# A transformer layer on eight cores: x loaded ahead of the weights, the first norms copied early, chunk 0 by halves

### What does this kernel compute?

```python
x = L0_attn_x                                  # (16, 512, 256) float32
x = x + 0.5 * _L0_ffn_ref(_layernorm(x), w_gate, w_up, w_down)
x = x + _L0_attn_ref(_layernorm(x), wq_w, wq_b, wk_w, wk_b, wv_w, wv_b)
x = x + 0.5 * _L0_ffn_ref(_layernorm(x), w_gate, w_up, w_down)

def _L0_ffn_ref(x, w_gate, w_up, w_down):      # hidden size 768, int32 weights times 1/127
    gate = jnp.einsum('bsd,hd->bsh', x, wg)
    up = jnp.einsum('bsd,hd->bsh', x, wu)
    h = jax.nn.silu(gate) * up
    return jnp.einsum('bsh,dh->bsd', h, wd)

def _L0_attn_ref(x, ...):                      # one head of 256, rotary positions, softmax
    q, k = _rope(q, cos, sin), _rope(k, cos, sin)
    scores = jnp.einsum('bqd,bkd->bqk', q, k) / jnp.sqrt(256.)
    return jnp.einsum('bqk,bkd->bqd', softmax(scores), v)
```

### What does the change do?

The queue of loads takes both halves of batch 0's x first, then the weights of chunks 0 and 1, and the halves of batch 1's x between the later weights. ScalarE's list has the first two `norm_hi` right behind the first weight conversion, and further conversions spread later. TensorE runs 28 warm-up transposes and 4 more between the two halves' turns; `norm 1 0` comes one chunk earlier. Chunk 0 takes the high products of gate and up of a half, then its low products, half by half. VectorE's list has a few steps in another order. The flag's branch has a hint, placed at the start of the program of each engine but SyncE.

```diff
@@ PLAN
-    norm 0 0, norm 0 1, chunk 0, chunk 1, chunk 2, norm 1 0, chunk 3, chunk 4, norm 1 1, chunk 5, chunk 6, down 0 0,
+    warm 28, norm 0 0, warm 4, norm 0 1, chunk 0, chunk 1, norm 1 0, chunk 2, chunk 3, chunk 4, norm 1 1, chunk 5, chunk 6, down 0 0,
@@ STEPS, scalar
-    gate_up_weight_hi 0, gate_up_weight_hi 1, gate_up_weight_hi 2, gate_up_weight_hi 3, norm_hi 0 0, norm_hi 0 1,
-    tanh 0, gate_up_weight_hi 4, tanh 1, hidden_hi 0, gate_up_weight_hi 5, down_weight_hi 0, tanh 2,
-    down_weight_hi 1, qkv_weight_hi 0, tanh 3, hidden_hi 1, down_weight_hi 2, tanh 4, norm_hi 1 0, hidden_hi 2,
+    gate_up_weight_hi 0, norm_hi 0 0, norm_hi 0 1, gate_up_weight_hi 1, tanh 0, gate_up_weight_hi 2, tanh 1,
+    hidden_hi 0, gate_up_weight_hi 3, norm_hi 1 0, tanh 2, hidden_hi 1, gate_up_weight_hi 4, tanh 3, hidden_hi 2,
+    gate_up_weight_hi 5, down_weight_hi 0, tanh 4, down_weight_hi 1, qkv_weight_hi 0, down_weight_hi 2,
@@ STEPS, vector
-    statistics 1 0, silu 0, hidden 0, normalise_early 1 0, silu 1, statistics 1 1, hidden 1, silu 2, hidden 2,
-    silu 3, normalise_early 1 1, hidden 3, silu 4, norm_lo 1 0, hidden 4, norm_lo 1 1, silu 5, hidden 5, silu 6,
+    statistics 1 0, silu 0, hidden 0, normalise_early 1 0, silu 1, hidden 1, statistics 1 1, silu 2, hidden 2,
+    norm_lo 1 0, silu 3, normalise_early 1 1, hidden 3, silu 4, hidden 4, norm_lo 1 1, silu 5, hidden 5, silu 6,
@@ both_runs
+            at_start = eng.mark_branch_hint_location()
             program(0)
...
-            with eng.If(wide > 0):
+            eng.br_lt(wide, 1, on_true=f"{name}_done", on_false=f"{name}_general").branch_hint(at_start)
+            with nc.body(f"{name}_general"):
...
+            nc.switch_bb(f"{name}_done")
@@ load_all
                 load_x(0, 0)
+                load_x(0, 1)
                 load_gate_up(0)
-                load_x(0, 1)
-                for h in range(1, CHUNKS):
-                    load_gate_up(h)
+                load_gate_up(1)
                 load_x(1, 0)
+                load_gate_up(2)
+                load_gate_up(3)
                 load_x(1, 1)
+                load_gate_up(4)
+                load_gate_up(5)
@@ chunk
+                    for halves in parts:
+                        tokens = tokens_of(halves)
+                        for w, ps, ready, taken in sides:
...
                             if h == 0 and w == GATE:
                                 wait(turned_hi, TURNS["norm", n, halves[-1]] + 1, len(TURNS))
+                            products(ps[m % 2][:, tokens], with_hi(h, w, n, tokens), last=False)
+                            if m > 0:
+                                with_lo(m, w, ps, ready, halves)
+                        if m == 0:
+
+                            for w, ps, ready, taken in sides:
+                                with_lo(m, w, ps, ready, halves)
@@ TensorE's program
+                def warm(count):
+                    for _ in range(count if run == 0 else 0):
+                        nc.tensor.transpose(gate_ps[1][:, 0:P], ident[:], ident[:])
...
-            for _ in range(WARM_UPS):
-                nc.tensor.transpose(gate_ps[1][:, 0:P], ident[:], ident[:])
-            both_runs(pe, program)
+            both_runs(pe, "tensor", program)
```

More of the change, by code:

```diff
@@ L192 @@
 NORMALISED_BY_VECTOR = [0, 1, 3]
-WARM_UPS = 22
 HALF_NORMS, SCORES = 2 * NORMS, BATCHES * TILES
@@ L306, in waits, with both_runs @@
             return wait, reuse
-        def both_runs(eng, program):
+        def both_runs(eng, name, program):
+            at_start = eng.mark_branch_hint_location()
             program(0)
@@ L434, in _ @@
             make_constants()
-            both_runs(pool, program)
+            both_runs(pool, "gpsimd", program)
         @block.scalar
@@ L542, in program @@
                         does[kind](*at)
-            both_runs(act, program)
+            both_runs(act, "scalar", program)
         @block.vector
@@ L694, in program @@
                         does[kind](*at)
-            both_runs(dve, program)
+            both_runs(dve, "vector", program)
         @block.tensor
@@ L728, in norm_turn, with with_hi, with_lo @@
                     last.then_inc(turned, 1)
+                def with_hi(h, w, n, tokens):
+                    return [(part[:, h, w, c], xt_hi[n % 3][:, c, tokens])
+                            for c in range(DC) for part in (gate_up_hi, gate_up_lo)[:ffn_passes - 1]]
+                def with_lo(m, w, ps, ready, halves):
+                    stream, h = stream_of(m), hidden_of(m)
+                    n, tokens = NORM_OF_STREAM[stream], tokens_of(halves)
+                    if h == 0 and w == GATE:
+                        wait(turned_lo, TURNS["norm", n, halves[-1]] + 1, len(TURNS))
+                    last = products(ps[m % 2][:, tokens], [(gate_up_hi[:, h, w, c], xt_lo[n % 3][:, c, tokens]) for c in range(DC)], first=False)
+                    if halves[-1] == halves_of(m)[-1]:
+                        last.then_inc(ready, 1)
                 def chunk(m):
@@ L736, in chunk @@
                         pe.wait_ge(gate_up_ready, h + 1)
[L737 to L751, removed]
+                    sides = ((GATE, gate_ps, gate_ready, silu_ready), (UP, up_ps, up_ready, hid_ready))
@@ new lines, in chunk @@
+                    for halves in parts:
+                        tokens = tokens_of(halves)
+                        for w, ps, ready, taken in sides:
+                            if halves == parts[0]:
+                                reuse(taken, m - 1, CHUNK_STEPS)
+                                if m == 2 * CHUNKS + 1:
+                                    wait(qk_taken, 4 * BATCHES, 4 * BATCHES)
+                                if h < 2:
+                                    reuse(out_taken, earlier_in_bank(("chunk", m), f"{('gate', 'up')[w]}{m % 2}", OUTS), len(OUTS))
@@ L864, in flag @@
                     nc.tensor.matmul(out_ps[0:1, 0:1], too_large_any[:], ones[:], start=True, stop=True).then_inc(out_ready, 1)
+                def warm(count):
+                    for _ in range(count if run == 0 else 0):
+                        nc.tensor.transpose(gate_ps[1][:, 0:P], ident[:], ident[:])
                 if run:
                     pe.wait_ge(weight_lo_ready, 2)
-                does = {"norm": norm_turn, "chunk": chunk, "down": down, "project": project, "values": values, "score": score,
+                does = {"warm": warm, "norm": norm_turn, "chunk": chunk, "down": down, "project": project, "values": values, "score": score,
                         "prob": prob_turn, "weigh": weigh, "flag": flag}
```

### What did one profiled run look like?

How to read it: one execution, slowest core, us unless ns; L and a number is a source line. 1 busy time by engine, 2 the same in 40 slices (tenths; PEclk the granted TensorE clock), 3 DMA queues, 4 the chain that set the end, 5 groups by cost and what they waited for, 6 DMA issues and landing times.

```text
span 139.2 us, 2280 instructions; the slowest of 8 cores (135.7 to 139.2 us)
## 1 busy us (share of the span) xinstructions
PE 126.0 (91%) x784; PEld 110.9 (80%) x784; DVE 99.0 (71%) x249; ACT 70.3 (51%) x139; POOL 67.1 (48%) x77
## 2 busy tenths in 40 slices
PE   5535999998999999999999889999999999999970
PEld 5523988768888889977888769888898999999970
DVE  0373678966788796798889597759788648888530
ACT  3134378989459903415553146536735631887300
POOL 2220107685979985971522726731329301367510
PEclk9965599999999999999999999999999999999997
DMA  3799940000000000000000000000000000300022
GB/s 110 162 275 359 320 168 0 0 7 0 0 0 2 0 5 0 0 0 0 5 0 2 0 2 0 5 0 0 0 0 0 0 5 0 151 0 7 0 82 82
DMA packets 3183, 6.09 MB, mean 44 GB/s; under 512 B 608, under 2 KB 992, under 8 KB 3168
## 3 DMA queue, kind: packets, MB, share of 16 engines
q1 hardware_dynamic: 3168, 5.90, 13.4%
HBM read 4.85 MB, written 1.05 MB: 42 GB/s over the span
## 4 chain that ended last, share of the span: by engine, by line


## 5 line engine op out<-in xcount | busy, mean ns | idle before, releaser
L405 POOL TENSOR_TENSOR hid_lo<-hid,hid_hi 128x512 fp32r<-128x512 f32 (+1 forms) x30 | 31.7, 1072 | 20.8 <-ACT hid_hi L487 20.8
L393 POOL TENSOR_TENSOR rstd<-var_eps,minus_half 128x2 f32<-128x2 f32 x12 | 9.4, 785 | 35.0 <-DVE var_eps L577 35.0
L478 ACT ACTIVATE gated<-gate_ps 128x512 f32<-128x512 f32 (+1 forms) x30 | 15.3, 509 | 15.0 <-PE gate_ps L703 14.8
L607 DVE SCALAR_TENSOR_TENSOR gated<-gated,gate_ps 128x512 f32<-128x512 f32 (+1 forms) x30 | 17.3, 577 | 7.2 <-ACT gated L478 6.8
L703 PE MATMUL gate_ps<-xt_hi,gate_up_hi 128*128 128x512 f32 (+1 forms) x62 | 17.9, 372 | 1.6 <-ACT xt_hi L470 1.6
L616 DVE TENSOR_TENSOR hid<-gated,up_ps 128x512 f32<-128x512 f32 (+1 forms) x30 | 17.4, 578 | 1.1 <-PE up_ps L703 0.5
L703 PE MATMUL gate_ps<-xt_lo,gate_up_hi 128*128 128x512 f32 (+1 forms) x62 | 17.3, 362 | 0.2 <-DVE xt_lo L600 0.2
L703 PE MATMUL up_ps<-xt_hi,gate_up_hi 128*128 128x512 f32 (+1 forms) x62 | 16.7, 352 | 0.0
L703 PE MATMUL up_ps<-xt_lo,gate_up_hi 128*128 128x512 f32 (+1 forms) x62 | 16.7, 351 | 0.0
L487 ACT ACTIVATE hid_hi<-hid 128x512 fp32r<-128x512 f32 (+1 forms) x30 | 15.9, 541 | 1.3 <-DVE hid L616 1.1
L571 DVE BATCH_NORM_STATS2 bn<-resid 128x6 f32<-128x256 f32 x24 | 9.0, 417 | 6.6 <-DMA resid<-x 6.4
(11 more groups left out here) (130 smaller groups left out, 330.0 us busy)
## 6 DMA issues: line engine op xcount, KB each, us to landing
gate_up_int<-gate_up SPq DMA_DIRECT2D x6, 256.0 KB, 7.8
resid<-x SPq DMA_DIRECT2D x4, 256.0 KB, 6.9
turned_qk<-down SPq DMA_DIRECT2D x1, 768.0 KB, 9.7
cross<-qkv SPq DMA_DIRECT2D x2, 256.0 KB, 10.0
rope_sb<-rope SPq DMA_DIRECT2D x1, 512.0 KB, 9.3
out<-resid SPq DMA_DIRECT2D x1, 512.0 KB, 2.7
prob<-qkv SPq DMA_DIRECT2D x1, 256.0 KB, 10.3
out<-resid SPq DMA_DIRECT2D x1, 256.0 KB, 2.7
```

The lines of the kernel that those rows point to most:

```text
L393: nc.gpsimd.tensor_tensor(rstd[:, half], var_eps[:, half], minus_half[:], ALU.pow).then_inc(rstd_ready, 1)
L405: nc.gpsimd.tensor_tensor(hid_tile(hid_lo, m), hid[:, m % 3, tokens], hid_tile(hid_hi, m).bitcast(F32), ALU.subtract).then_inc(hid_lo_read ...
L478: nc.scalar.activation(gated[:, m % 2, tokens], gate_ps[m % 2][:, tokens], ACT.Tanh, scale=0.5 * WEIGHT_SCALE).then_inc(tanh_ready, 1)
L607: nc.vector.scalar_tensor_tensor(gated[:, m % 2, tokens], gated[:, m % 2, tokens], 1.0, gate_ps[m % 2][:, tokens], ALU.add, ALU.mult).then ...
```

### How long did it take before?

| what | value |
|---|---|
| time, median of 3 runs | 140.73 us (140.38 to 140.75) |
| time of the profiled execution | 141.03 us |
| its span, slowest core (core 7) | 139.2 us, mean granted clock 0.957 |
| its span, fastest core (core 6) | 135.7 us, mean granted clock 0.985 |
| core 7: TensorE busy | 126.0 us (91%) |
| core 7: VectorE busy | 99.0 us (71%) |
| core 7: ScalarE busy | 70.3 us (51%) |
| core 7: GpSimd busy | 67.1 us (48%) |

### What was expected?

TensorE was taken as the bound: waiting, then slow, in the first 21 us, and nearly always busy afterwards. Core 7 gains up to 6 us; 5 taken off for the slowest core gives 135.7 us, range 134.0 to 138.4.

### Did it help?

The edit saved 2.9% of the run time.

| what | before | after |
|---|---|---|
| time, median of 4 runs | 140.56 us (140.31 to 140.75) | 136.58 us (135.99 to 136.75) |
| time of the profiled execution | 141.03 us | 136.51 us |
| its span, slowest core (core 7 in both) | 139.2 us | 134.7 us |
| its span, fastest core | 135.7 us | 132.8 us |
| core 7: TensorE busy | 126.0 us (91%) | 125.0 us (93%) |

The ratio of after to before is 0.9711, with a 95% interval of 0.9675 to 0.9746: the kernel is 2.9% faster, by 3.98 us.

A forecast was written before the change was run, and what follows sets the result against it.

The forecast's parts named there:

- Chunk 0 would start near 8.8 us, 4 us earlier: Start of core 7: with x's second half landing near 4.9 us, TensorE begins chunk 0 near 8.8, not at 12.78.
- the sum: Chunk 0's start on core 7: weights landing near 7.5 us, 0.63 for conversion, about 0.6 for the copy, giving near 8.8.
- More warm-ups and an earlier norm would hold the clock: TensorE between 14 and 16 us, granted 0.50 of its clock after an idle gap: the change should close most of this gap.
- Chunk 2 would end near 15.6 us, and core 7 would gain up to 6 us: At full clock chunk 2 ends near 15.6 us with batch 1's turn done, against 21.6 before: up to 6 us gained.
- The slowest core would save 5 us: Whole kernel: the slowest core probably saves less than core 7's up to 6 us, as landing times vary; 5 taken off.
- The branch hints would be worth nothing: End of the kernel: hints counted as nothing, because the last stores and SyncE's wait for them set the end.
- The way to slower: Start: x's second half lands late, clock stays half through chunk 2, conversions stall TensorE: 141.5 us; chance of slower 0.04.

### Why was the prediction right, and where it was off?

**The main cause.** Before, on core 7, TensorE idled for most of the time from 5.5 to 12.8 us and then ran its first chunks at half clock. ScalarE copied the first normalised half only after four weight conversions, the last of which waited for a load until 11.52 us, and x's second half was third in the queue. The change loads x first and copies first. On core 7 chunk 0 starts at 8.88 us and not at 12.78, and the clock stays at 1.00, so that chunk 3 starts at 15.87 us and not at 21.34. Of these 5.47 us, 4.5 reach the end of the span, as TensorE is busy almost without a gap from there on (108.2 of the 111 us from 16 to 127). The runs show both orders to be needed: with the copies put back behind the conversions the kernel took 141.4 us, with the loads put back (batch 1's turn left at its new place) 139.4 us, and with the orders but none of the added warm-ups, the new chunk 0 or the hints 136.62 us, against 136.58 for the whole change and 140.56 before. VectorE's few swaps and the moved turn were never taken back by themselves.

**Chunk 0 would start near 8.8 us, 4 us earlier.** Right for core 7: 8.88 us, 3.90 earlier. x's second half was taken up at 4.62 us where "near 4.9" was forecast, and the weights at 7.19 where "near 7.5" was. That the sum came out to 0.1 us has some luck in it. The weights were 0.3 us early, and a step that the sum didn't have took this back: the copy waited 0.31 us for the first turn, which TensorE took up only behind its 28 warm-ups, though VectorE had scaled the half by 6.42 us. On two of the eight cores the warm-ups held the copy up so, by 0.31 and 0.76 us. And before, three more conversions stood between the first one and the copy (at 8.73, 9.70 and 11.52 us), not two as the prediction has it; the sum doesn't use their number. In the mean of the eight cores chunk 0 began at 11.5 us before and at 8.9 after, 2.6 earlier: core 7 had been the latest.

**More warm-ups and an earlier norm would hold the clock.** It held on every core, but the earlier norm and copy do most of it. 38 warm-ups alone gave 140.26 us (ratio 0.9993, no gain clear of the noise): the wait for the copy was still there behind them, and on the slowest core the clock fell just behind it, at 13.6 us. The orders with the old 22 warm-ups kept the clock up on five of eight cores. The three others ended at 135.7 to 135.9 us and not at 133.2 to 134.0. That the added warm-ups keep such cores up would fit, but the new chunk 0 was left out together with them, and in the median these runs show no difference.

**Chunk 2 would end near 15.6 us, and core 7 would gain up to 6 us.** Nearly right: chunk 3 followed at 15.87 us, 0.3 later than forecast, and the gain was 5.47. The 6 was also a little large because it took the end of the turn before as 21.6, while chunk 3 had begun at 21.34.

**The slowest core would save 5 us.** This is the mis-sized term: the median fell by 3.98 us, to 136.58 where 135.7 was forecast. Two things make the difference of 1.0 us between 5 and 3.98, about half each.
- The start's gain doesn't carry over one for one. On core 7 it was 5.47 us at chunk 3, 5.21 at the first product of `down` (24.86 against 30.07) and 5.13 at VectorE's last operation (129.95 against 135.08). In the span it was 4.5. Most of what is missing lies in the tail behind that last operation, which grew from 4.1 to 4.75 us, as the last stores took 3.1 us to land and not 2.7. The 0.26 us up to `down` are lost in a stage near 20 us where VectorE and GpSimd set the pace. With GpSimd held back there, TensorE's wait of 0.78 us vanished and VectorE waited 1.50 us instead, and the first product of `down` stayed at 24.84.
- The 5 us were sized on the slowest core of one profiled execution, which had taken 141.03 us, 0.47 above the median of before, and were then taken off a median (140.73 us). Between the two profiled executions the fall is 4.52 us, and between the medians 3.98. The slowest core of an execution is an extreme: there the first product of `down` came 5.21 us earlier, over the eight cores 3.4 us in the mean, and the mean span fell from 137.6 to 133.9 us, by 3.7.

That the growth of the tail comes from eight cores now storing at nearly the same time (VectorE's last operation starts at 129.4 to 130.6 us, before at 131.6 to 135.1) would fit, but no run isolates it.

**The branch hints would be worth nothing.** Right in the time: without them the kernel took 136.56 us. The reason given, that the last stores set the end, holds for the slowest cores only. On the others the end came at least 4.0 us after VectorE's last operation without hints, and with them 3.0 to 3.9 us after it on 14 of 32 cores. The Trainium skill, page "Runtime: NRT & Kernel Launch", section "Instruction fetch mechanics", says that a taken branch whose target isn't in the window of loaded pages makes the engine fetch it before it goes on. The floor that is missing on those cores with the hints agrees, and no run here times the fetch itself.

**The way to slower.** The rival forecast 141.5 us if x landed late, the clock stayed low and later conversions stalled TensorE. None of this occurred: x's second half was there by 4.62 us on core 7, the clock held, and the copies stood ahead of the later conversions. A kernel with the copies put back behind the conversions took 141.4 us: the danger lay in moving the loads without ScalarE's list. That the two figures agree is chance, since x landed early there.

### What carries over to other kernels?

The order of a load queue and the order of the in-order list that consumes it are one thing: with the rest of the change in place, the new list alone gave a third of the gain, and the new loads alone a loss of 0.4%. At the start of a kernel, look for an engine's first useful result that stands behind preparation needed only later, and move that ahead before adding warm-ups; with a wait of 5.09 us left behind 32 warm-ups the clock fell all the same. Warm-ups have a price too: they stand ahead of real work on the same engine, and here they held the first turn up on two cores. Size a change on the mean of the cores as well as on the slowest one, which may be an extreme. When a wait on one engine disappears, check who waits next for the same buffers before counting it as won.

### What did the runs show of the hardware?

- Two scalings on VectorE (128x256 float32, from SBUF to SBUF) took 0.41 us each alone, and 1.01 and 1.36 us while GpSimd ran subtractions of 1.30 us back to back.
- The clock fell late in a wait or behind it, and came back late. In the kernel with the late copies (core 6) TensorE was idle from 8.07 to 13.16 us; the clock was granted at 1.00 up to 12.2 us, at 0.50 from 12.4, and still at 0.50 from 14 to 18 us, when TensorE was fully busy. In the kernel before (core 7) it fell between 7.8 and 8.0 us, in an idle stretch from 5.54 to 9.09. With 38 warm-ups (core 4) it fell at 13.6, 0.9 us after chunk 0 had begun. The price is paid by the work after the gap.
- With hints on the final branch the end of a core's span came as little as 2.97 us after VectorE's last operation; without them it never came under 4.02 us on 32 cores.
